# Building the FFN weight by input chunks instead of output blocks, with the FFN matmuls after the last chunk

**Trace summary.** The page is one execution under the profiler, slowest core; times in us unless marked ns, Lnnn a source line. Parts: engine busy times, 40 slices in busy tenths (PEclk is TensorE's granted clock), DMA queues, the critical chain, the costliest instruction groups (busy, mean ns, idle before and its releaser), DMA issues.

```text
span 2699.5 us, 21545 instructions; the slowest of 8 cores (2657.3 to 2699.5 us)
## 1 busy us (share of the span) xinstructions
PE 1620.4 (60%) x7787; PEld 764.7 (28%) x7928; DVE 955.2 (35%) x1549; ACT 528.9 (20%) x651; POOL 128.6 (5%) x116
## 2 busy tenths in 40 slices
PE   1113234444445545555788888888888888637897
PEld 1111011111122212222343433343333343313343
DVE  5563312233333333332133333333333333453454
ACT  2232221223222222222211111111111111110111
POOL 0001000000000001100000000000000000011000
PEclk9999577777777777778899999999999999858999
DMA  7247777677777777764122222222222220099544
GB/s 152 105 102 109 108 109 116 108 123 121 117 121 121 117 117 120 138 107 80 24 39 40 40 39 40 40 39 40 40 39 40 40 39 17 8 201 196 159 165 160
DMA packets 397833, 245.23 MB, mean 91 GB/s; under 512 B 203040, under 2 KB 375072, under 8 KB 393632
## 3 DMA queue, kind: packets, MB, share of 16 engines
q0 software_dynamic: 231168, 75.50, 25.6%
q1 hardware_dynamic: 166560, 168.34, 22.5%
HBM read 277.37 MB, written 41.94 MB: 118 GB/s over the span
## 4 chain that ended last, share of the span: by engine, by line
PE 42%; DMA 26%; DVE 14%; issue 10%; ACT 6%; POOL 1%; DVEq 0%; SPq 0%; ACTq 0%; another core or an unknown queue 0%; POOLq 0%
PE pfA L575 25%; DMA pnbg<-pwT 14%; PE pfA L352 5%; PE pS L352 4%; DMA xT_fc<-xT 3%; DMA pnq<-nwT 3%; DVE pnbg L400 2%; ACT pnq L396 2%; ACT sq_b L720 2%; DVE sT_b L671 2%; DMA wout_sb<-woutT 2%; PE pT L607 1%; DMA wg_sb<-wgateT 1%; DMA outT<-outb 1%; DVE Wacc L411 1%
## 5 line engine op out<-in xcount | busy, mean ns | idle before, releaser
L575 PE MATMUL pfA<-xnT,wq_sb 128*128 128x512 bf16 x2993 | 710.8, 390 | 53.9 <-ACT q_dim L591 28.1
L352 PE MATMUL pfA<-xnT,wg_sb 128*128 128x512 bf16 x502 | 142.2, 450 | 593.4 <-DVE g_st L441 519.9
L575 PEld LDWEIGHTS pfA<-xnT,wq_sb 128*128 128x128 bf16 x3072 | 299.2, 100 | 405.2 <-issue 85.2
L400 DVE TENSOR_TENSOR pnbg<-pnbg,pnq 128x2048 bf16<-128x2048 bf16 x64 | 146.5, 2289 | 635.3 <-ACT pnq L396 635.2
L352 PEld LDWEIGHTS pfA<-xnT,wg_sb 128*128 128x128 bf16 x512 | 56.6, 113 | 678.6 <-issue 639.2
L671 DVE TENSOR_TENSOR sT_b<-pS,decT_all 128x512 bf16<-128x512 f32 x128 | 88.4, 691 | 319.2 <-PE pS L659 319.2
L392 ACT ACTIVATE pnbg<-pnbg 128x2048 bf16<-128x2048 bf16 x64 | 121.7, 1902 | 388.5 <-DMA pnbg<-pwT 388.4
L728 DVE SCALAR_TENSOR_TENSOR O_st<-pO,csb,gate_h 128x256 bf16<-128x256 f32 x128 | 61.9, 484 | 309.0 <-ACT sq_b L720 305.9
L895 PE MATMUL pfA<-O_sb,wout_sb 128*128 128x512 bf16 x502 | 128.4, 412 | 46.6 <-DVE s L903 34.4
L396 ACT ACTIVATE pnq<-pnq 128x2048 f32<-128x2048 f32 x64 | 121.4, 1897 | 24.4 <-DMA pnq<-nwT 23.3
L240 PE MATMUL pT<-id_bf,xntok 128*128 128x128 bf16 x256 | 29.8, 310 | 145.9 <-DVE xntok L229 145.9
(11 more groups left out here) (106 smaller groups left out, 1410.1 us busy)
## 6 DMA issues: line engine op xcount, KB each, us to landing
pnq<-nwT SPq DMA_DIRECT2D x64, 1024.0 KB, 15.5
pnbg<-pwT POOLq DMA_DIRECT2D x64, 512.0 KB, 26.7
wq_sb<-wqkvT POOLq DMA_DIRECT2D x16, 1536.0 KB, 14.1
xtile<-x SPq DMA_DIRECT2D x16, 1024.0 KB, 6.2
xT_fc<-xT SPq DMA_DIRECT2D x16, 1024.0 KB, 8.0
outT<-outb SPq DMA_DIRECT2D x64, 256.0 KB, 2.9
wg_sb<-wgateT POOLq DMA_DIRECT2D x16, 512.0 KB, 14.0
gate_scr<-gate_stA SPq DMA_DIRECT2D x16, 512.0 KB, 3.4
```

The costliest lines, as they stand in the source:

```text
L352: r = e.matmul(pbank[:], wg_sb[b][:, fc * HD:(fc + 1) * HD], xnT[:, fc * T + tg * 512: fc * T + tg * 512 + 512], start=(fc == 0), stop=(fc ...
L400: (lambda sl, sq: lambda e: e.tensor_sub(out=pnbg[sl][:], in0=pnbg[sl][:], in1=pnq[sq][:]))(sl, sq),
L575: r = e.matmul(pfA[par][:], wq_sb[hb][:, fc * 384 + sel * 128: fc * 384 + (sel + 1) * 128], xnT[:, fc * T + tg * 512: fc * T + tg * 512 + ...
```

**Starting point.**

| | us |
|---|---|
| two timed runs | 2715.99 and 2800.81, median 2758.4 |
| the profiled execution's own time | 2701.0 |
| its span, slowest of 8 cores | 2699.5 |
| PE (TensorE) busy | 1620.4 (60%) |
| DVE (VectorE) busy | 955.2 (35%) |
| ACT (ScalarE) busy | 528.9 (20%) |

**Reference program.**

```python
xn = layernorm(x)                                  # (8, 2048, 2048)
# recurrent branch, 16 heads of width 128
q, k, v = split(silu(xn @ w_qkv.T))
out = scan over blocks of 256 tokens with decays exp(-slope * ...)
out = norm_w * out * rsqrt(mean(out * out) + 1e-6)
gate = sigmoid(xn @ w_gate.T)
s = (gate * out) @ w_out.T
# FFN branch: its weight is computed from 4 pairs of float32 matrices
soft = sigmoid(pweight) - sigmoid(nweight)         # (2048, 2048, 4)
weight = einsum("oin,n->oi", soft, exps * sigmoid(mask_weight)) * scale
g = silu(xn @ weight.T + bias)
x = x + s * g
```

**Change tried.** The FFN weight is built by chunks of 128 input rows instead of 128 output columns, so a load reads whole row pieces of 1024 elements. Both pwT and nwT go through GpSimd's queue with a cast to bfloat16, into eight half-width buffers that come free after the sigmoid; the sigmoids write to separate buffers. A chunk holds one slice of the contraction for all outputs, so all FFN matmuls come after the last chunk. Their eviction is now a Silu with bias on ScalarE, and the Silu of stage D goes. The gate weights load in float32 into one buffer on SyncE's queue and are cast on VectorE. The first qkv weight is loaded at the start of the kernel, into a buffer that lives through stages A to C. Nothing else changes.

```diff
+    tok_wq0 = sch.op("G", lambda e: e.dma_start(
+        out=wq_sb0[:].rearrange("p (c j) -> p c j", j=384),
+        in_=wqkvT_ap[0].rearrange("(c p) j -> p c j", p=128)),
+        inc=True, sem="wq0")
...
-    pnbg = [esPN.enter_context(nc.sbuf_tensor(f"pnbg{i}", [128, D], BF16))
-            for i in range(NSLP)]
-    pnq = [esPN.enter_context(nc.sbuf_tensor(f"pnq{i}", [128, D], F32))
-           for i in range(NSLQ)]
+    pnbg = [esPN.enter_context(nc.sbuf_tensor(f"pnbg{i}", [128, D // 2], BF16))
+            for i in range(8)]
+    sgp = [esPN.enter_context(nc.sbuf_tensor(f"sgp{i}", [128, D // 2], BF16))
+           for i in range(2)]
+    sgn = [esPN.enter_context(nc.sbuf_tensor(f"sgn{i}", [128, D // 2], BF16))
+           for i in range(2)]
...
         def emit_wg_load(h):
             b = h % 2
-            tok_wg[h] = sch.op("G", (lambda h, b: lambda e: e.dma_start(
-                out=wg_sb[b][:].rearrange("p (c j) -> p c j", j=HD),
-                in_=wgateT_ap[h].rearrange("(c p) j -> p c j", p=128)))(h, b),
-                waits=[tok_gmm.get((h - 2, NTG - 1)),
-                       tok_xn if h < 2 else None], inc=True, sem=f"wg{b}")
+            tok_wgl[h] = sch.op("Q", (lambda h: lambda e: e.dma_start(
+                out=wg_f32[:].rearrange("p (c j) -> p c j", j=HD),
+                in_=wgateT_ap[h].rearrange("(c p) j -> p c j", p=128)))(h),
+                waits=[tok_wg.get(h - 1),
+                       tok_xn if h < 2 else None], inc=True, sem="wgf")
+            tok_wg[h] = sch.op("V", (lambda h, b: lambda e: e.tensor_copy(
+                out=wg_sb[b][:], in_=wg_f32[:]))(h, b),
+                waits=[tok_wgl[h], tok_gmm.get((h - 2, NTG - 1)),
+                       tok_xn if h < 2 else None], inc=True)
...
-                tok_pn[(u, 0)] = sch.op("G",
-                    (lambda ob, n, sl: lambda e: e.dma_start(
-                        out=pnbg[sl][:].rearrange("p (c o) -> p c o", o=128),
-                        in_=pwT_ap[n][:, ob * 128:(ob + 1) * 128].rearrange(
-                            "(c p) o -> p c o", p=128)))(ob, n, sl),
-                    waits=[tok_comb.get((u - NSLP, 1))],
-                    inc=True, sem=f"pn{sl}")
+                    tok_pn[(ui, 0)] = sch.op("G",
+                        (lambda ic, n, hf, bg: lambda e: e.dma_start(
+                            out=pnbg[bg][:],
+                            in_=pwT_ap[n, ic * 128:(ic + 1) * 128,
+                                       hf * HD2:(hf + 1) * HD2]))(ic, n, hf, bg),
+                        waits=[tok_sig.get((ui - 4, 0))],
+                        inc=True, sem=f"pn{bg}")
+                    tok_pn[(ui, 1)] = sch.op("G",
+                        (lambda ic, n, hf, bq: lambda e: e.dma_start(
+                            out=pnbg[bq][:],
+                            in_=nwT_ap[n, ic * 128:(ic + 1) * 128,
+                                       hf * HD2:(hf + 1) * HD2]))(ic, n, hf, bq),
+                        waits=[tok_sig.get((ui - 4, 1))],
+                        inc=True, sem=f"pn{bq}")
+                    tok_sig[(ui, 0)] = sch.op("S",
+                        (lambda ui, bg, sp: lambda e: e.activation(
+                            out=sgp[sp][:], in_=pnbg[bg][:], func=AF.Sigmoid))(ui, bg, sp),
+                        waits=[tok_pn[(ui, 0)], tok_comb.get((ui - 2, 1))], inc=True)
+                    tok_comb[(ui, 0)] = sch.op("V",
+                        (lambda ui, sp: lambda e: e.tensor_sub(
+                            out=sgp[sp][:], in0=sgp[sp][:], in1=sgn[sp][:]))(ui, sp),
+                        waits=[tok_sig[(ui, 0)], tok_sig[(ui, 1)]],
+                        hard=[tok_comb.get((ui - 2, 1))], inc=True)
...
-        emit_pn_ob(0)
-        emit_pn_ob(1)
+        emit_pn_chunk(0)
+        emit_pn_chunk(1)
         emit_wg_load(0)
         emit_wg_load(1)
         for step in range(NH):
...
             if step + 2 < NFC:
-                emit_pn_ob(step + 2)
-            emit_ffn_ob(step)
+                emit_pn_chunk(step + 2)
+        tok_wffn = tok_wchunk[NFC - 1]
...
+        for fc in range(NFC):
+            for tg in range(NTG):
...
+                tmm_ = sch.op("T", mmfn(fc, tg, pbank),
+                    waits=[tok_wffn, tok_gse.get(gidx - 4),
+                           tok_last_gate_ev if gidx < 4 else None], inc=True)
+                bse = gidx % 2
+                tok_gse[gidx] = sch.op("S",
+                    (lambda fc, tg, pbank, bse: lambda e: e.activation(
+                        out=g_st[bse][:], in_=pbank[:], func=AF.Silu,
+                        bias=biasW[:, fc:fc + 1]))(fc, tg, pbank, bse),
+                    waits=[tmm_, tbias, tok_gev.get(gidx - 2)], inc=True)
...
-            tok_gl[fc] = sch.op("S", (lambda fc, fb: lambda e: e.activation(
-                out=g_fc[fb][:], in_=g_fc[fb][:], func=AF.Silu))(fc, fb),
-                waits=[tok_gl[fc]], inc=True)
```

More of the change, by code:

```diff
@@ L159, in build_program @@
     xnT = esABC.enter_context(nc.sbuf_tensor("xnT", [128, NFC * T], BF16))
+    wq_sb0 = esABC.enter_context(nc.sbuf_tensor("wq_sb0", [128, NFC * 384], BF16))
     esPN = contextlib.ExitStack()
-    NSLP = 4
-    NSLQ = 3
-    pnbg = [esPN.enter_context(nc.sbuf_tensor(f"pnbg{i}", [128, D], BF16))
-            for i in range(NSLP)]
-    pnq = [esPN.enter_context(nc.sbuf_tensor(f"pnq{i}", [128, D], F32))
-           for i in range(NSLQ)]
+    pnbg = [esPN.enter_context(nc.sbuf_tensor(f"pnbg{i}", [128, D // 2], BF16))
[4 more added lines that the diff above has]
+           for i in range(2)]
     Wacc = esPN.enter_context(nc.sbuf_tensor("Wacc", [128, D], F32))
@@ L269, in build_program @@
         wg_sb = [sbB(f"wg_sb{i}", (128, NFC * HD), BF16) for i in range(2)]
+        wg_f32 = sbB("wg_f32", (128, NFC * HD), F32)
         gate_st = [sbB("gate_stA", (128, T), BF16)]
@@ L325, in build_program @@
         tok_gst = {}
-        tok_evac = {}
         tok_pn = {}
@@ L329, in build_program @@
         tok_comb = {}
-        tok_wob = {}
-        tok_gev = {}
-        tok_gse = {}
+        tok_wchunk = {}
+        tok_wgl = {}
         def emit_wg_load(h):
             b = h % 2
-            tok_wg[h] = sch.op("G", (lambda h, b: lambda e: e.dma_start(
-                out=wg_sb[b][:].rearrange("p (c j) -> p c j", j=HD),
-                in_=wgateT_ap[h].rearrange("(c p) j -> p c j", p=128)))(h, b),
-                waits=[tok_gmm.get((h - 2, NTG - 1)),
-                       tok_xn if h < 2 else None], inc=True, sem=f"wg{b}")
+            tok_wgl[h] = sch.op("Q", (lambda h: lambda e: e.dma_start(
[7 more added lines that the diff above has]
+                       tok_xn if h < 2 else None], inc=True)
         def emit_gate_head(h):
@@ L345, in emit_gate_head @@
             for tg in range(NTG):
-                cidx = h * 8 + tg
-                pbank = (pfA + pS)[cidx % 4]
+                gi4 = h * NTG + tg
+                pbank = (pfA + pS)[gi4 % 4]
                 def mmfn(h, b, tg, pbank):
@@ L359, in emit_gate_head @@
                     waits=[tok_wg[h], tok_xn,
-                           tok_evac.get(cidx - 4)], inc=True)
+                           tok_gst.get(gi4 - 4)], inc=True)
                 tok_gst[h * NTG + tg] = sch.op("S",
@@ L365, in emit_gate_head @@
                     waits=[tok_gmm[(h, tg)], tok_gsd.get(h - 1)], inc=True)
-                tok_evac[cidx] = tok_gst[h * NTG + tg]
             tok_gsd[h] = sch.op("Q", (lambda h, gb: lambda e: e.dma_start(
@@ L369, in emit_gate_head, with emit_pn_chunk @@
                 waits=[tok_gst[h * NTG + NTG - 1]], inc=True, sem="gsd0")
-        def emit_pn_ob(ob):
-            prev_cast = tok_wob.get(ob - 1)
+        HD2 = D // 2
+        def emit_pn_chunk(ic):
+            prev_cast = tok_wchunk.get(ic - 1)
             for n in range(NBITS):
-                u = ob * NBITS + n
-                sl = u % NSLP
-                sq = u % NSLQ
-                tok_pn[(u, 0)] = sch.op("G",
-                    (lambda ob, n, sl: lambda e: e.dma_start(
-                        out=pnbg[sl][:].rearrange("p (c o) -> p c o", o=128),
-                        in_=pwT_ap[n][:, ob * 128:(ob + 1) * 128].rearrange(
-                            "(c p) o -> p c o", p=128)))(ob, n, sl),
-                    waits=[tok_comb.get((u - NSLP, 1))],
-                    inc=True, sem=f"pn{sl}")
[L384 to L418, removed]
-                waits=[tok_xn],
-                hard=[tok_comb[(ob * NBITS + NBITS - 1, 1)]], inc=True)
@@ L422, in emit_ffn_ob @@
[L422 to L451, removed]
@@ L453, in build_program @@
-        emit_pn_ob(0)
-        emit_pn_ob(1)
+                for hf in range(2):
+                    ui = ic * 8 + n * 2 + hf
+                    bg = ui % 4
+                    bq = 4 + ui % 4
+                    sp = ui % 2
+                    tok_pn[(ui, 0)] = sch.op("G",
[16 more added lines that the diff above has]
```

(57 more changed lines are left out.)

**Effect.** The kernel now needs 8.9% less time.

| | before | after |
|---|---|---|
| time, median of the runs, us | 2727.88 (10 runs) | 2485.44 (11 runs) |
| ratio of the times | | 0.911, 95% interval 0.908 to 0.9141 |
| profiled execution's own time, us | 2701.0 | 2486.54 |
| its span, us | 2699.5 | 2484.5 |
| last FFN matmul's eviction starts, us | 1242.81 | 1012.32 |

A forecast was written before the change was run, and what follows sets the result against it. The prediction took weight loads at wqkvT's speed to bound the FFN weight stage, ending near 1040 instead of 1243 us: 200 us earlier, less 30 for queueing, plus 10 from Silu. From 2716 us it forecast 2535, range 2430 to 2660.

The forecast's parts named there:

- Each 1 MB arrives in 512-byte pieces; after, pieces are 4 KB: FFN weight loads: short pieces before, longer pieces after, with a chunk's 8.4 MB then landing at wqkvT's speed.
- the bursts: FFN weight stage before: ScalarE holds the gate's eviction ahead of the next sigmoids, so weight buffers are refilled in bursts.
- At that speed a chunk takes 38 us: FFN weight stage: a chunk's 8.4 MB at wqkvT's speed, 3.1 MB in 14.1 us, takes 38 us.
- the sum: FFN weight stage: 188 + 16 x 38 = 796 us, then gate head 18 and FFN matmuls 225, ending near 1040.
- The FFN matmuls after all chunks, 225 us with "nothing else beside them": End of the FFN weight stage: matmuls wait for all chunks, then stay busy 2 x 112.6 = 225 us, alone.
- The early wqkvT load brings nothing: After the FFN stage: loading the qkv weight early gains nothing, because the chain of decay exponentials still follows.
- Moving Silu out of the last stage frees perhaps 10 us: Last stage: taking the Silu out was to save perhaps 10 us.
- I take back 30 us for queueing: FFN weight stage: 30 us deducted for queueing from the 200 us by which it should end earlier.
- The way to the other side: GpSimd's shared queue delays the gate weight, blocking VectorE; chunks stay 52 us, bare FFN adds 225: 2770 us; slower 0.08.

**Why the prediction was right in its time and wrong in its reason.**

**The main cause.** The kernel gained because the weight loads stopped standing still once in every step. Before, VectorE combined weight block h + 1, then evicted the FFN matmuls of block h - 1; only then were the banks that take TensorE's results free for gate head h (its matmuls waited 519.9 us for that eviction in 14 steps); and only after that head could the next gate weight load go out, which stood ahead of the next block's loads in GpSimd's queue. So load, combination, gate head and the next load followed each other: GpSimd's queue waited 853.7 us for gate matmuls in 14 steps, and in the step read closely the DMA engines stood nearly still for some 27 us. The change takes the FFN matmuls and their eviction out of the steps. Gate heads then run early, GpSimd's queue waits instead for ScalarE's sigmoids to free the next weight buffer (309.8 us in 88 waits from 250 to 790 us, with the busy share of the DMA engines at 0.88), and a step falls from 67.0 to 37.9 us.

Two runs show it. With nothing changed in the kernel before but the queue order (weight loads ahead of the gate weight's load and of the gate's store), the time fell to 2435.79 us, ratio 0.8916, below that of the whole change (0.911): the hold cost more than the change gained. With the gate weight's load put back at its old place in GpSimd's queue in the kernel after, the gate's matmuls held the queue once, for 29.5 us, and the time was 2425.97 us: moving that load away was not what freed the queue. The change also takes nwT out of SyncE's queue, where it stood behind the gate's store; what taking out the FFN matmuls and moving nwT are worth apart is not shown.

The Trainium skill's page "DMA: Bandwidth & Descriptors", section "Anatomy of one DMA", says that DMA engines do not wait on semaphores (the signals by which one engine waits for another); a wait happens on the sequencer that issues, before the dispatch. The trace agrees: between 402 and 429 us the wait sat in front of one load, four loads behind it went out right after it, and the DMA share in between was 0.00 to 0.20.

**"Each 1 MB arrives in 512-byte pieces; after, pieces are 4 KB": right, but a small part.** With the 512-byte pieces put back alone, the kernel after took 2540.06 us, 55 us more. That is less than a quarter of the gain of 242 us, though part of the price fell into gaps that the kernel after leaves. With 4 KB pieces alone, the kernel before became slower: 2892.19 us in its fastest execution against 2720.24. The prediction named the bursts too, but put them down to ScalarE's eviction ahead of the sigmoids. The gaps between the bursts were the larger part, and what made them was the order in two DMA queues.

**"At that speed a chunk takes 38 us": right number, wrong limit.** The prediction took the chunk's 8.4 MB at the speed at which wqkvT lands. A step took 37.9 us, but not because the loads could go no faster: the busy share of the DMA engines was 0.88. About 4 us were lost to the new float32 gate weight, for which VectorE waited some 16 us in each step (238.0 us in 15 waits), mostly beside the loads. With its cast moved behind the chunk the kernel took 2431.75 us, and with the gate weight loaded as before the change 2425.97 us at 33.1 us a step. So this part of the change cost some 54 to 60 us, and that the two errors, a load speed set too low and a wait that the sum left out, met at 38 us is luck.

**The FFN matmuls after all chunks, 225 us with "nothing else beside them": right.** They ran from 791 to 1012 us, 221 us. These are the price of the new order. The last weight cast moved from 1183.9 to 776.1 us, 408 us earlier, but stage B ended only 230 us earlier (1242.81 to 1012.32), both on the slowest core. As means of the eight cores the last cast came 389 us earlier, the last FFN matmul 212 us earlier, and the span was 212 us shorter, so all of the gain in the profiles lies ahead of stage C. With the queue order alone, where the FFN matmuls stay between the loads, a step is 10 us longer than after (47.9) and the kernel still 50 us shorter.

**"The early wqkvT load brings nothing": right.** From the last FFN eviction to the first long run of qkv matmuls it was 54.1 us before (1242.81 to 1296.95) and 55.1 us after (1012.32 to 1067.39), the decay chain in both.

**"Moving Silu out of the last stage frees perhaps 10 us": wrong.** VectorE had waited 111.4 us for that Silu, and after the change waits 85.9 us for the load that fed it. From the first load of g to the last addition, stage D took 325.8 us before and 324.3 us after, means of the eight cores. The loads and stores of x take 46.8% of the chain there after the change (2100 to 2490 us); that they set the time of the stage is read from this and was not tested.

**"I take back 30 us for queueing": too careful.** Without it the sum was 2505 us, 20 above the measured time; the FFN matmuls began at 791 us where the sum has 814 (188 + 608 + 18). The way to the other side, a gate weight that waits and holds VectorE, was real in its mechanism (some 16 us of waiting a step) but ran mostly beside the loads. Its 2770 us is too high even by its own terms: a chunk of 52 us ends the stage near 1263 us, 20 later than before, which with the 30 us for queueing still counted and 10 for Silu gives about 2756.

**What to carry to other kernels.**

When DMA engines idle in a stage that waits for DMA, look at what the issuing queue itself waits for: one load that waits for a buffer holds every load behind it. Move such a load, or a store that waits for late work, behind the loads whose buffers are already free; here that alone was worth 10.8%, without any new layout. And the busy time of a load's piece on a DMA engine is not a price to add up while pieces overlap: added up, the short pieces came to some 15 us a chunk, and put back they cost 3.4.

**What the runs showed of the hardware that was not expected.**

Pieces eight times shorter (512 bytes instead of 4 KB read) cost only 3.4 us of a chunk of 8.4 MB in the kernel after, where they also filled gaps. In the kernel before, pieces eight times longer made it slower, 2892.19 us against 2720.24 in the fastest executions, with pwT landing in 37.2 us instead of 25.6 on one core; the cause of that is open. Subtracting two bfloat16 tiles of 1024 columns took 688 ns, where 2048 columns with one float32 operand took 2289 ns, so half the columns took less than a third of the time. The Trainium skill's page "VectorE: DVE Perf Modes", perf-mode tier table, gives 1224 ns for a bfloat16 and 2293 ns for a float32 tensor_tensor of 2048 elements; the 2289 ns, with one of the two operands in float32, agree with its float32 figure, and no row here has a bfloat16 one of 2048.
